# Another order of the steps in the loop body of a fused attention and FFN kernel

## The chip, the cores and the metric

One NeuronCore of one Trainium2 chip runs the whole program. The metric is the device time of one execution in microseconds (us). The engines are PE (TensorE), DVE (VectorE), ACT (ScalarE), POOL (GpSimd) and SP (SyncE, which here only issues DMAs).

## The reference

For 8 batches of 512 tokens with 256 features, one transformer layer with adaptive layer norm:

```
h = layernorm(x) * (1 + ca) + sa
c_q, c_kv = h @ w_dq.T, h @ w_dkv.T                      # 192 and 64 wide
q = concat(c_q @ w_uq.T, rope(c_q @ w_qr.T)); k = concat(c_kv @ w_uk.T, rope(h @ w_kr.T)); v = c_kv @ w_uv.T
x = x + ga * (softmax(q k^T / sqrt(80) + causal mask) v @ w_out.T)      # 16 heads, 16 + 64 wide
h = layernorm(x) * (1 + cb) + sb
logits = h @ gate_weight.T                               # 32 experts; the 8 best give weights of 8 groups
y = sum over groups g of w[t, g] * (silu(h @ gate_g) * (h @ up_g)) @ down_g
x = x + gb * y
```

The modulation vectors sa, ca, ga, sb, cb, gb come from a small matrix product for each batch.

## The kernel before

The batches are worked one after the other: a setup part, then the loop body for batches 0 to 6 (seven passes), then a last part for batch 7. The body is software-pipelined: a pass finishes batch b and already does the first part of batch b + 1. It is unrolled, so an engine never branches.

The work is cut into named steps, and a text gives their order. A step is `kind.digits`; the first digit is 0 for batch b and 1 for batch b + 1, the others are the group of four heads g (0 to 3) and the piece. Every engine walks the same text and does only its own part of each step, so the text fixes the order within each engine; between the engines semaphores alone decide. A change of the text is thus a change of up to five orders. The steps that matter here, with the lines of their instructions:

- `rope.bgth` (PE, L1053 to L1055, 6 matmuls of 128x512): the rope projection of keys (t = 0) or queries (t = 1) of group g, half h. `rotate` (DVE, L919) multiplies it with the table, `combine` (POOL, L590 and L591) adds the two halves, `hi` (ACT, L725) and `lo` (POOL, L597) split the result for the exact matmul.
- `kcon`, `qcon` (PE): content part of keys and queries; `kcon_hi`, `qcon_hi` (ACT, L731, L736), `kcon_lo`, `qcon_lo` (DVE, L925, L931); `move_k`, `move_q` (SP, L537, three DMAs each) put them into `cont`.
- `maxima.bgi` (PE, L1178 and L1183, row groups of 32): three steps for each group give products for the maximum of each row; `reduce` (DVE, L943) reads them, `shift` (PE, L1190) transposes the maxima, `shifted` (DVE, L950) puts them into `cont`. `shift` needs all three reductions of the group.
- `score.bgn` (PE, L1206), `exp` (ACT, L746), `clear` (POOL, L624: causal zeros), `value` (PE, L1222), `attn_out` (DVE, L958 to L967: transposes, division).
- `stats1`, `pow1`, `norm1`, `turn1`, `modulate1`, `low1`: layer norm of the next batch. The same with 2: layer norm ahead of the FFN. `turn` are the transposes on PE (L1114), `norm` four activations on ACT (L684), `pow` four small operations on POOL (L578 to L583), `low` is on DVE (L903).
- `latent`, `values`: the latent vectors and the values. `mix` (PE, L1234): output projection, and `mixed` (DVE, L977 and L981): residual and statistics. `wofold` (POOL, L607): gated output weights.
- `logits`, `turn_l`, `top`, `ex`, `top2`, `turn_w`, `wT`: routing. `gate`, `up`, `tanh`, `gated`, `upped`, `weigh`, `weighed`, `inner_hi`, `inner_lo`, `down`, `join`: the FFN. `loads`, `load_next`, `store`: transfers with HBM.
- `warm`: in the last part only, matmuls whose result nobody uses.

PE writes to seven PSUM banks in turn (`ring`, RING = 7) and a fixed bank `av` for the values. A `score` or `maxima` step takes four banks, most other PE steps one. A step that takes a bank waits until the step that had it seven places earlier in the order has been read. So the order also decides which reader a PE step waits for:

```python
def bank(b, part, place):
    return ring[(place if part == "setup" else NSETUP + b * NBODY + place) % RING]
```

A pass takes 150 places. In the order of before, `mix.00 mix.01 rope.1100 values.10 rope.1101 maxima.100 maxima.101 turn2.00 values.11 turn2.01` is PE's sequence at the end of the attention of batch b, and `score.012 maxima.021 maxima.022 turn1.10 turn1.11 value.011 shift.02` stands in its front half. `join.01` is DVE's last step of a pass and `hi.111` ACT's; `values.11` is done long before.

Of the kernel before, what the change touches and what calls it, by code (L numbers as in the profile page):

```python
# [84 lines left out]
reduce.010 combine.020 score.001 qcon_hi.01 qcon_lo.01 rope.0210 exp.001 maxima.011 rotate.0210 clear.001 rope.0211
reduce.011 maxima.012 rotate.0211 value.000 reduce.012 combine.021 value.001 score.002 kcon.01 exp.002 shift.01
rope.0300 kcon_hi.01 clear.002 hi.020 kcon_lo.01 rope.0301 shifted.01 move_k.02 hi.021 lo.020 stats1.1 value.002
move_q.02 score.010 lo.021 rotate.0300 rope.0310 rotate.0301 exp.010 attn_out.00 score.011 clear.010 rotate.0310
# [11 lines left out]
values_out.11 up.00 logits_copy.0 turn_l.0 gate.00 top.0 rotate.1110 up.01 tanh.00 rotate.1111 ex.0 gate.01 top2.0  # L100
gate.02 tanh.01 gated.00 turn_w.0 gated.01 up.02 wT.0 upped.00 tanh.02 upped.01 gate.03 wT_lo.0 weigh.00 weigh.01
weighed.00 up.03 gated.02 inner_hi.00 tanh.03 upped.02 gate.04 inner_lo.00 gated.03 weigh.02 tanh.04 gate.05 gated.04
weighed.01 up.04 tanh.05 upped.03 inner_hi.01 weighed.02 inner_lo.01 weigh.03 upped.04 weigh.04 inner_hi.02 up.05
gated.05 inner_lo.02 weighed.03 weigh.05 weighed.04 inner_hi.03 maxima.102 upped.05 inner_lo.03 down.00 weighed.05
# [1241 lines left out]
```

## Time and profile before

| | |
|---|---|
| Median of 3 runs | 1019.94 us (1018.78 to 1020.3) |
| The profiled execution | 1020.3 us |
| Its span, first to last instruction | 1018.6 us |
| Mean granted TensorE clock | 0.981 of full speed |
| Busy share: PE, PE weight loads, DVE, ACT, POOL | 95%, 69%, 67%, 42%, 49% |
| Setup, seven passes, last batch | 65 us, 831 us, 117 us, and 5 us to the end |

Busy time is the time in which an instruction of the engine is under way. Matmuls overlap: the next starts before the one ahead of it has ended, so what tells of PE's pace is the distance of the starts. A row of the timeline holds several instructions in a row of one line and kind; its first number is the start in us from the start of the span, the second the time from the first start to the last end, and `[0.69 <-DVE mcol L943]` says that the engine had been idle for 0.69 us and what released it.

### The profile page before, as it was taken

To read this page: it belongs to the slowest core of one execution; us is meant where nothing else is said; L and a number is where in the kernel's file an instruction comes from. 1 tells how busy PE (TensorE), PEld (TensorE's weight loads), DVE (VectorE), ACT (ScalarE), POOL (GpSimd) and SP (SyncE) were. 2 spreads that over 40 slices of the span, in tenths; PEclk is the share of its full clock that TensorE was granted. 3 is DMA by queue.
4 is the path that set the end of the run, shared out by engine and by line. 5 is a ranking of instruction groups with operands and counts; after the bars stand their busy time and mean duration, and the time that the engine had idled before them with its cause. 6 is when DMAs were issued, how large, how long until landed. Compare 5 with 4: busy or idle time off the path is not lost.

```text
span 1018.6 us, 23971 instructions
## 1 busy us (share of the span) xinstructions
PE 962.8 (95%) x9847; PEld 704.9 (69%) x9847; DVE 685.2 (67%) x1371; ACT 426.2 (42%) x780; POOL 496.8 (49%) x462
## 2 busy tenths in 40 slices
PE   5789999999999999999999999999999999998897
PEld 3546667766687677866777667866778667875566
DVE  5676767675776757667676758777576766766334
ACT  5234444264433634344442644245443445333332
POOL 2345454673545552663625644555526636356202
PEclk9889999999999999999999999999999999999999
DMA  6322010210102101200102101030002101011000
GB/s 205 81 87 84 33 62 2 75 63 2 63 1 95 43 11 53 73 33 33 63 2 73 64 2 63 7 99 33 33 33 73 49 17 63 1 53 64 2 1 21
DMA packets 37599, 48.73 MB, mean 48 GB/s; under 512 B 9386, under 2 KB 23210, under 8 KB 37490
## 3 DMA queue, kind: packets, MB, share of 16 engines
q1 hardware_dynamic: 37490, 47.20, 13.9%
q8 instruction: 78, 1.28, 0.5%
q14 instruction: 31, 0.25, 0.1%
HBM read 17.80 MB, written 4.21 MB: 22 GB/s over the span
## 4 chain that ended last, share of the span: by engine, by line
PE 75%; DVE 9%; ACT 6%; POOL 4%; issue 3%; DMA 2%; SPq 2%; POOLq 0%; DVEq 0%; ACTq 0%
PE ring L1206 15%; PE ring L1053 11%; PE ring L1054 9%; PE ring L1055 9%; PE ring L1178 7%; PE av L1222 7%; ACT pt L746 3%; DVE mcol L943 3%; PE ring L1283 2%; PE ring L1285 2%; PE ring L1284 2%; DVE prod L919 2%; PE ring L1190 2%; PE ring L1114 1%; SPq L537 1%
## 5 line engine op out<-in xcount | busy, mean ns | idle before, releaser
L746 ACT ACTIVATE pt<-ring 128x384 f32<-128x384 f32 (+1 forms) x384 | 171.0, 533 | 256.7 <-PE ring L1206 226.8
L943 DVE TENSOR_REDUCE mcol<-ring 128x1 f32<-128x128 f32 (+3 forms) x512 | 211.1, 482 | 47.8 <-PE ring L1183 47.2
L624 POOL TENSOR_SCALAR_AFFINE_SELECT pt<-pt 128x512 f32<-128x512 f32 x128 | 81.0, 646 | 215.4 <-ACT pt L746 215.4
L919 DVE TENSOR_TENSOR prod<-ring,table 128x1024 f32<-128x1024 f32 x128 | 154.5, 1217 | 44.4 <-PE ring L1055 40.1
L1206 PE MATMUL ring<-rows 32*128 32x512 f32 (+3 forms) x3072 | 172.2, 329 | 6.5 <-ACT pt L746 5.3
L1206 PEld LDWEIGHTS ring<-rows 32*128 32x128 f32 x3072 | 127.4, 184 | 53.4 <-issue 20.4
L597 POOL TENSOR_TENSOR rows<-prod,rows 128x1024 fp32r<-128x1024 f32 x64 | 152.6, 2390 | 17.3 <-ACT rows L725 16.4
L590 POOL TENSOR_TENSOR prod<-prod 128x512 f32<-128x512 f32 x64 | 82.0, 1281 | 87.2 <-DVE prod L919 86.6
L1178 PE MATMUL ring<-rows 32*128 32x512 f32 (+3 forms) x1024 | 89.9, 361 | 16.3 <-DMA cont<-h_lo 4.7
L725 ACT ACTIVATE rows<-prod 128x1024 fp32r<-128x1024 f32 x64 | 67.7, 1073 | 88.0 <-POOL prod L591 83.1
L1222 PE MATMUL av<-pt,vals 128*17 128x512 f32 (+3 forms) x1024 | 87.3, 447 | 4.3 <-POOL pt L624 4.3
L1178 PEld LDWEIGHTS ring<-rows 32*128 32x128 f32 x1024 | 49.6, 185 | 59.9 <-ACT pt L746 21.8
L615 POOL TENSOR_TENSOR pt_rounded<-pt,xn_rounded 128x512 fp32r<-128x512 f32 x16 | 20.7, 1297 | 138.4 <-ACT xn_rounded L765 138.4
L1206 PE MATMUL ring<-cont 32*128 32x512 f32 (+3 forms) x1024 | 83.3, 317 | 0.0
L591 POOL TENSOR_TENSOR prod<-prod 128x512 f32<-128x512 f32 x64 | 82.1, 1283 | 0.0
L1053 PE MATMUL ring<-h_hi,gu_lo 128*128 128x512 f32 x192 | 78.0, 406 | 0.0
L1054 PE MATMUL ring<-h_lo,gu_hi 128*128 128x512 f32 x192 | 75.8, 395 | 0.0
L1055 PE MATMUL ring<-h_hi,gu_hi 128*128 128x512 f32 x192 | 75.7, 394 | 0.0
L1053 PE MATMUL ring<-h_hi,wq_lo 128*128 128x512 f32 x160 | 69.3, 433 | 0.0
L1054 PE MATMUL ring<-h_lo,wq_hi 128*128 128x512 f32 x160 | 64.0, 400 | 0.0
L1055 PE MATMUL ring<-h_hi,wq_hi 128*128 128x512 f32 x160 | 63.8, 399 | 0.0
L1283 PE MATMUL ring<-dn_hi,pt_rounded 128*128 128x256 f32 x192 | 56.1, 292 | 1.3 <-POOL pt_rounded L615 1.3
(189 smaller groups left out, 1798.5 us busy)
## 6 DMA issues: line engine op xcount, KB each, us to landing
cont<-h_hi SPq DMA_DIRECT2D x96, 128.0 KB, 2.0
cont<-h_lo SPq DMA_DIRECT2D x96, 128.0 KB, 2.0
xn<-x_dram SPq DMA_DIRECT2D x8, 512.0 KB, 4.7
xr<-x_dram SPq DMA_DIRECT2D x8, 512.0 KB, 4.2
out_dram<-xr SPq DMA_DIRECT2D x8, 512.0 KB, 3.2
gate_bc<-gates_scratch SPq DMA_DIRECT2D x8, 256.0 KB, 4.4
pt<-wmod_dram SPq DMA_DIRECT2D x1, 1536.0 KB, 6.7
pt<-gup_t_dram SPq DMA_DIRECT2D x16, 96.0 KB, 2.5
```

The costliest lines, as they stand in the source:

```text
L590: pool.tensor_tensor(two[:, 1, :], one[:, 0, :], two[:, 1, :], ALU.subtract)
L591: pool.tensor_tensor(two[:, 0, :], two[:, 0, :], one[:, 1, :], ALU.add).then_inc(combined.sem, 1)
L597: pool.tensor_tensor(rows[:, par, t, 1, :, :], two, rows[:, par, t, 0, :, :].bitcast(F32), ALU.subtract)\
L746: sc.activation(pt[:, PT_AT[n] + h * w:PT_AT[n] + (h + 1) * w], ps[:, 0:w], ACT.Exp, scale=SCALE).then_inc(exp_ready.sem, 1)
L919: ve.tensor_tensor(prod[:, s % PROD, :, :], ps[:, :].unsqueeze(1).broadcast_to([P, 2, S]), table[:, :, :], ALU.mult).then_inc(rotated.sem, 1)
L943: last = ve.reduce_max(mcol[:, q, h * HR + ONE_ROW:h * HR + ONE_ROW + 1], ps[:, at:at + (q + 1) * P], AX_X)
L1053: pe.matmul(ps, wlo(c), xhi(c), start=c == 0, stop=False)
L1054: pe.matmul(ps, whi(c), xlo(c), start=False, stop=False)
L1055: last = pe.matmul(ps, whi(c), xhi(c), start=False, stop=c == EC - 1)
L1178: pe.matmul(places[h][:, at:at + (t + 1) * P], q[head, t * P:(t + 1) * P], k[head, 0:(t + 1) * P], start=p == 0 and at == 0, stop=False, s ...
L1206: last = pe.matmul(places[h][:, at:at + w], k[head, j * P:(j + 1) * P], q[head, q0:q0 + w], start=p == 0 and at == 0, stop=done, skip_grou ...
L1222: last = pe.matmul(av[HR * h:HR * h + VW, q0:q0 + w], vals[:, j, g % 2, (g // 2) * HG + h, :], pt[:, own:own + w], start=j == 0, stop=j == ...
```

## The change

The text BODY_ORDER, which is used for all seven passes, is replaced by another order of the same 260 steps. The orders of the setup and of the last batch stay. The diff, cut to the stretches of which the text below speaks:

```diff
 BODY_ORDER = """
-rope.0200 score.000 rotate.0200 load_next.1 rope.0201 exp.000 loads.0 maxima.010 rotate.0201 clear.000 qcon.01
...
-pow1.1 value.010 exp.011 maxima.020 combine.030 norm1.1 rope.0311 reduce.020 score.012 clear.011 rotate.0311
-maxima.021 combine.031 exp.012 move_q.03 maxima.022 hi.030 move_k.03 reduce.021 hi.031 clear.012 turn1.10 reduce.022
-turn1.11 lo.030 modulate1.10 value.011 modulate1.11 low1.10 shift.02 maxima.030 shifted.02 low1.11 value.012
-reduce.030 score.020 attn_out.01 score.021 exp.020 maxima.031 clear.020 exp.021 value.020 reduce.031 clear.021 lo.031
...
-kcon.10 rope.1011 attn_out.03 kcon_hi.10 wofold.0 qcon.10 rotate.1011 mix.00 qcon_hi.10 qcon_lo.10 combine.101
-kcon_lo.10 move_q.10 mix.01 mixed.00 move_k.10 hi.101 rope.1100 mixed.01 move_q.11 values.10 rope.1101 stats2.0
-values_out.10 rotate.1100 pow2.0 move_k.11 maxima.100 rotate.1101 norm2.0 maxima.101 reduce.100 combine.110 turn2.00
-values.11 modulate2.00 reduce.101 turn2.01 lo.101 rope.1110 modulate2.01 low2.00 rope.1111 hi.110 low2.01 logits.0
...
-inner_hi.04 reduce.102 inner_hi.05 inner_lo.04 inner_lo.05 lo.110 shift.10 join.00 down.01 combine.111 shifted.10
-hi.111 join.01 lo.111 store.0
+score.000 load_next.1 rope.0200 exp.000 maxima.010 rotate.0200 loads.0 rope.0201 reduce.010 clear.000 maxima.011 rope.0210 ...
+... maxima.012 qcon_hi.01 clear.001 qcon_lo.01 combine.021 value.000 reduce.012 score.002 shift.01 exp.002 move_k.02 value.001 shifted.01 stats1.1 score.010 ...
+... maxima.021 rotate.0310 clear.011 value.010 combine.030 reduce.021 score.012 norm1.1 rope.0311 exp.012 move_q.03 maxima.022 move_k.03 rotate.0311 clear.012 turn1.10 reduce.022 combine.031 turn1.11 value.011
+modulate1.10 modulate1.11 shift.02 value.012 shifted.02 hi.030 low1.10 score.020 hi.031 attn_out.01 maxima.030 exp.020 low1.11 wofold.0 score.021 reduce.030 clear.020 maxima.031 ...
+... qcon.10 ... value.031 lo.100 qcon_hi.10 latent_lo.1 value.032 qcon_lo.10 rope.1010 attn_out.03 move_q.10 rope.1011 rotate.1010 kcon.10 mix.00 kcon_hi.10 rotate.1011 kcon_lo.10 combine.101
+mix.01 mixed.00 move_k.10 rope.1100 move_k.11 mixed.01 hi.101 values.10 move_q.11 stats2.0 values_out.10 maxima.100 rotate.1100 pow2.0 lo.101 norm2.0 reduce.100 turn2.00 turn2.01 rope.1101 modulate2.00
+rope.1110 modulate2.01 low2.00 maxima.101 low2.01 rotate.1101 gate.00 rotate.1110 combine.110 gate.01 tanh.00 reduce.101 logits.0 ... maxima.102 ...
+... down.00 weighed.05 inner_lo.04 inner_hi.05 inner_lo.05 down.01 join.00 rotate.1111 combine.111 values.11 join.01 values_out.11 lo.110 hi.111 store.0 lo.111
```

PE's own order after it begins score.000, rope.0200, maxima.010; has maxima.020, rope.0301, score.011, rope.0310, maxima.021, value.010, score.012, rope.0311, maxima.022 in the front half; mix.00, mix.01, rope.1100, values.10, maxima.100, turn2.00, turn2.01, rope.1101, rope.1110, maxima.101, gate.00 in the middle; and rope.1111, weigh.05, down.00, down.01, values.11 at the end. On DVE rotate.1111 stands between join.00 and join.01.

## Rows read from the trace of the kernel before

**Rows 1.** The page, parts 1 (busy time) and 4 (chain that ended last).

```profile
PE 962.8 (95%) x9847; PEld 704.9 (69%) x9847; DVE 685.2 (67%) x1371; ACT 426.2 (42%) x780; POOL 496.8 (49%) x462
...
PE 75%; DVE 9%; ACT 6%; POOL 4%; issue 3%; DMA 2%; SPq 2%; POOLq 0%; DVEq 0%; ACTq 0%
```

**Rows 2.** Windows, passes 1, 2, 4, 6: stretch, us, busy by engine, PEclk, DMA.

```profile
187.67:306.11 118.44, 115.64 (x1220) 85.16 (x1219) 82.68 (x166) 51.32 (x95) 61.24 (x55) 0.99 0.13 44
306.11:423.34 117.23, 114.60 (x1220) 84.78 (x1219) 82.65 (x166) 51.31 (x95) 61.27 (x55) 1.00 0.13 44
...
541.90:658.98 117.08, 114.47 (x1221) 84.69 (x1220) 82.43 (x166) 51.30 (x95) 61.21 (x55) 1.00 0.13 44
...
777.83:896.31 118.48, 116.16 (x1220) 85.33 (x1219) 82.91 (x167) 51.72 (x95) 61.33 (x56) 0.99 0.13 44
```

**Rows 3.** Timeline of PE, pass 4, front half: start, us, line, operation, tiles.

```profile
575.51 1.34 PE L1178 MATMUL ring<-rows 32*128 32x384 f32 x7
...
578.92 1.09 PE L1114 MATMUL ring<-ident,xn 128*128 128x128 f32 x8
...
581.48 0.66 PE L1190 MATMUL ring<-ident,mcol 128*128 128x128 f32 x4 [0.69 <-DVE mcol L943]
582.07 0.76 PE L1178 MATMUL ring<-rows 32*128 32x512 f32 x8
...
583.07 0.84 PE L1222 MATMUL av<-pt,vals 128*17 128x256 f32 x16
...
587.03 0.62 PE L1206 MATMUL ring<-rows 32*128 32x384 f32 x5 [0.62 <-ACT pt L746]
```

**Rows 4.** Timeline of PE, pass 4, from mix.00 to turn2.00.

```profile
613.99 1.97 PE L1234 MATMUL av<-xn,room 128*128 128x256 f32 x8
615.79 1.89 PE L1234 MATMUL ring<-xn,room 128*128 128x256 f32 x8
617.33 0.58 PE L1053 MATMUL ring<-h_hi,wk_lo 128*128 128x512 f32 x1
...
619.39 0.39 PE L1053 MATMUL ring<-h_hi,wk_lo 128*128 128x512 f32 x1
...
620.99 0.73 PE L1178 MATMUL ring<-rows 32*128 32x512 f32 x8
...
624.01 0.66 PE L1114 MATMUL ring<-ident,xn 128*128 128x128 f32 x4 [0.20 <-ACT xn L684]
```

**Rows 5.** Timeline of DVE, pass 4: front half, then around mix.00.

```profile
582.17 0.75 DVE L950 SCALAR_TENSOR_TENSOR cont<-cont,cst,ring 128x512 fp32r<-128x512 f32 x1 [0.15 <-PE ring L1190]
...
587.32 0.71 DVE L967 STREAM_TRANSPOSE room<-room 128x512 f32<-128x512 f32 x1
...
613.13 0.71 DVE L967 STREAM_TRANSPOSE room<-room 128x512 f32<-128x512 f32 x1
613.77 1.18 DVE L919 TENSOR_TENSOR prod<-ring,table 128x1024 f32<-128x1024 f32 x1
...
615.48 0.67 DVE L925 TENSOR_TENSOR h_hi<-ring,h_hi 128x512 fp32r<-128x512 f32 x1
...
617.72 0.69 DVE L977 TENSOR_TENSOR xr<-xr,ring 128x512 f32<-128x512 f32 x1
```

**Rows 6.** Timeline of POOL, pass 4: pow2's first operation.

```profile
619.92 0.23 POOL L578 TENSOR_SCALAR small<-small 128x4 f32<-128x4 f32 x1 [2.39 <-DVE small L890]
```

**Rows 7.** Timeline of ACT, pass 4: norm2.

```profile
621.88 2.08 ACT L684 ACTIVATE xn<-xr,small 128x256 f32<-128x256 f32 x4 [1.64 <-POOL small L583]
```

**Rows 8.** Timeline of SP, pass 4: move_k.10.

```profile
617.57 1.74 SPq L537 DMA_DIRECT2D cont<-h_hi  x3
```

**Rows 9.** Timeline of PE, last batch: turn2.

```profile
977.45 1.09 PE L1114 MATMUL ring<-ident,xn 128*128 128x128 f32 x8 [2.42 <-ACT xn L684]
```

**Rows 10.** Windows, last batch: the stretch behind the transposes.

```profile
978.87:982.28 3.41, 3.41 (x10) 1.99 (x9) 1.39 (x2) 2.08 (x4) 0.00 (x0) 0.50 0.00 0
```

**Rows 11.** Timeline of ACT, end of pass 6: hi.111.

```profile
895.15 1.06 ACT L725 ACTIVATE rows<-prod 128x1024 fp32r<-128x1024 f32 x1 [6.88 <-POOL prod L591]
```

More of the change, by code:

```diff
@@ L83 @@
 BODY_ORDER = """
-rope.0200 score.000 rotate.0200 load_next.1 rope.0201 exp.000 loads.0 maxima.010 rotate.0201 clear.000 qcon.01
[L85 to L88, printed above, removed]
@@ L89 @@
-pow1.1 value.010 exp.011 maxima.020 combine.030 norm1.1 rope.0311 reduce.020 score.012 clear.011 rotate.0311
-maxima.021 combine.031 exp.012 move_q.03 maxima.022 hi.030 move_k.03 reduce.021 hi.031 clear.012 turn1.10 reduce.022
-turn1.11 lo.030 modulate1.10 value.011 modulate1.11 low1.10 shift.02 maxima.030 shifted.02 low1.11 value.012
-reduce.030 score.020 attn_out.01 score.021 exp.020 maxima.031 clear.020 exp.021 value.020 reduce.031 clear.021 lo.031
-maxima.032 value.021 reduce.032 score.022 shift.03 exp.022 rope.1000 shifted.03 clear.022 score.030 rotate.1000
@@ L94 @@
-value.022 rope.1001 exp.030 attn_out.02 score.031 rotate.1001 clear.030 combine.100 value.030 exp.031 score.032
-clear.031 latent.1 exp.032 rope.1010 hi.100 clear.032 latent_hi.1 value.031 lo.100 latent_lo.1 value.032 rotate.1010
-kcon.10 rope.1011 attn_out.03 kcon_hi.10 wofold.0 qcon.10 rotate.1011 mix.00 qcon_hi.10 qcon_lo.10 combine.101
-kcon_lo.10 move_q.10 mix.01 mixed.00 move_k.10 hi.101 rope.1100 mixed.01 move_q.11 values.10 rope.1101 stats2.0
-values_out.10 rotate.1100 pow2.0 move_k.11 maxima.100 rotate.1101 norm2.0 maxima.101 reduce.100 combine.110 turn2.00
@@ L99 @@
-values.11 modulate2.00 reduce.101 turn2.01 lo.101 rope.1110 modulate2.01 low2.00 rope.1111 hi.110 low2.01 logits.0
[L100 to L103, printed above, removed]
@@ L104 @@
-gated.05 inner_lo.02 weighed.03 weigh.05 weighed.04 inner_hi.03 maxima.102 upped.05 inner_lo.03 down.00 weighed.05
-inner_hi.04 reduce.102 inner_hi.05 inner_lo.04 inner_lo.05 lo.110 shift.10 join.00 down.01 combine.111 shifted.10
-hi.111 join.01 lo.111 store.0
+score.000 load_next.1 rope.0200 exp.000 maxima.010 rotate.0200 loads.0 rope.0201 reduce.010 clear.000 maxima.011 rope.0210 rotate.0201 reduce.011 kcon.01 combine.020 rope.0211 kcon_hi.01 rotate.0210 score.001 rotate.0211 qcon.01 exp.001 kcon_lo.01 maxima.012 qcon_hi.01 clear.001 qcon_lo.01 combine.021 value.000 reduce.012 score.002 shift.01 exp.002 move_k.02 value.001 shifted.01 stats1.1 score.010 hi.020 move_q.02 clear.002 hi.021 lo.020 value.002 rope.0300 exp.010 attn_out.00 lo.021 maxima.020 rotate.0300 rope.0301 reduce.020 pow1.1 score.011 clear.010 rotate.0301 rope.0310 exp.011 maxima.021 rotate.0310 clear.011 value.010 combine.030 reduce.021 score.012 norm1.1 rope.0311 exp.012 move_q.03 maxima.022 move_k.03 rotate.0311 clear.012 turn1.10 reduce.022 combine.031 turn1.11 value.011 modulate1.10 modulate1.11 shift.02 value.012 shifted.02 hi.030 low1.10 score.020 hi.031 attn_out.01 maxima.030 exp.020 low1.11 wofold.0 score.021 reduce.030 clear.020 maxima.031 exp.021 value.020 reduce.031 clear.021 lo.030 maxima.032 value.021 reduce.032 score.022 lo.031 shift.03 exp.022 rope.1000 shifted.03 clear.022 score.030 rotate.1000 value.022 rope.1001 exp.030 attn_out.02 score.031 rotate.1001 clear.030 value.030 exp.031 score.032 clear.031 combine.100 latent.1 exp.032 qcon.10 hi.100 clear.032 latent_hi.1 value.031 lo.100 qcon_hi.10 latent_lo.1 value.032 qcon_lo.10 rope.1010 attn_out.03 move_q.10 rope.1011 rotate.1010 kcon.10 mix.00 kcon_hi.10 rotate.1011 kcon_lo.10 combine.101 mix.01 mixed.00 move_k.10 rope.1100 move_k.11 mixed.01 hi.101 values.10 move_q.11 stats2.0 values_out.10 maxima.100 rotate.1100 pow2.0 lo.101 norm2.0 reduce.100 turn2.00 turn2.01 rope.1101 modulate2.00 rope.1110 modulate2.01 low2.00 maxima.101 low2.01 rotate.1101 gate.00 rotate.1110 combine.110 gate.01 tanh.00 reduce.101 logits.0 tanh.01 hi.110 gated.00 maxima.102 gated.01 logits_copy.0 turn_l.0 reduce.102 up.00 gate.02 top.0 up.01 tanh.02 ex.0 top2.0 up.02 gate.03 gated.02 turn_w.0 upped.00 tanh.03 shift.10 upped.01 wT.0 gate.04 gated.03 wT_lo.0 gate.05 tanh.04 upped.02 shifted.10 weigh.00 gated.04 tanh.05 weigh.01 weigh.02 up.03 gated.05 weighed.00 weighed.01 weigh.03 inner_hi.00 weigh.04 up.04 upped.03 inner_hi.01 inner_lo.00 weighed.02 weighed.03 up.05 inner_hi.02 inner_lo.01 upped.04 inner_hi.03 inner_lo.02 rope.1111 upped.05 weighed.04 inner_lo.03 weigh.05 inner_hi.04 down.00 weighed.05 inner_lo.04 inner_hi.05 inner_lo.05 down.01 join.00 rotate.1111 combine.111 values.11 join.01 values_out.11 lo.110 hi.111 store.0 lo.111
```

## The prediction

> **What bounds the kernel now.** I read the page first: TensorE (PE) is busy for 95% of the span, and the chain that ended last runs 75% on PE [rows 1]. So the thing to look at is PE's own order, and where it stands still inside it. The windows come next, one for each pass of the loop body [rows 2]. The passes 1 to 6 run from 187.67 to 896.31 us, so 708.64 / 6 = 118.11 us each. They are of two kinds: two passes have a mean granted clock of 1.00 and take 117.23 and 117.08, the other four have 0.99 and take (708.64 - 234.31) / 4 = 118.58. I work on the pass from 541.90 to 658.98, which is undisturbed (117.08), and put the clock in afterwards.
>
> Then PE's timeline of that pass. In the front half [rows 3] PE waits for banks of the ring: the second and third quarter of the row maxima stand back to back and take 578.92 - 575.51 = 3.41 us, where a maxima step that waits for nothing takes 1.00 (582.07 to 583.07). Then 0.69 before shift.02, and 0.62 inside score.021. At the turn to the FFN [rows 4] PE does mix.00 (1.80), mix.01 (1.54), rope.1100 with values.10 (2.06), rope.1101 (1.60), maxima.100 and maxima.101 with a short wait (3.02), and reaches the transposes turn2.00 at 624.01. The other engines' timelines show what had to be done by then [rows 5 to 7]: the residual add and its statistics on DVE (from 617.72), four small operations on POOL (from 619.92), and four activations on ACT, which end at 621.88 + 2.08 = 623.96. The transpose starts 0.05 us after that. So in the order of before this chain, 624.01 - 617.72 = 6.29 us long, is covered by PE's own work to within 0.20 us. That is the place to watch.
>
> **The change, part by part.** No instruction is added or taken away; each engine gets the same steps in another order. So every cost is a wait, or a neighbour. All times below are of one pass.
>
> *Front half, up to mix.00: -0.9.* Score.012 and rope.0311 now stand between maxima.021 and maxima.022, and maxima.021 is parted from maxima.020. VectorE (DVE), which reads these banks for the row maxima, keeps pace, and the 3.41 - 2.00 = 1.4 us go, with some 0.4 of smaller waits (-1.8). Against that: score.010 follows shift.01 with only value.001 between. In before a shift step's transposes begin at 581.48 and the next user waits for a 0.75 us operation on DVE (582.17 to 582.92 [rows 3, 5]), 1.44 in all, where value.001 and the shift cover 1.2: +0.3. The same pair, shift.02 and score.020 with value.012 between, costs +0.3. The 0.69 before shift.02 stays: it hangs on the reductions of maxima.022 as before. Score.020, maxima.030, score.021 and maxima.031 stand in one row, and low1.11 is behind attn_out.01 (some 2.2 us on DVE: two transposes of 0.71, row 587.32 [rows 5], and two smaller operations), while the second bank of maxima.030 is that of low1.11. I worked the banks through: maxima.030 waits 1.3, score.021 0.65, maxima.031 0.4, together 2.35, where before loses some 1.8 there (read off the same timeline; the 0.62 is one part of it): +0.55. Qcon.10 goes ahead of the values steps: -0.2. Others nothing. Sum -0.95, taken as -0.9. Bounds: -1.8 (none of the new waits) and +0.5 (they come to double). The moves of keys and queries for maxima.020 have their own cover: they start when score.002 is full, and need some 3.4 us for each of the two, of which the last overlaps; PE has score.010, value.002 and rope.0300 to do. Between nothing and +1.2; I take nothing.
>
> *Mix.00 to turn2.00: +0.7, with less in it.* Here the change takes rope.1101 and maxima.101 from ahead of turn2 and puts them behind. I count from the end of attn_out.03's last transpose on DVE, 613.13 + 0.71 = 613.84 [rows 5], which releases mix.00. In before turn2.00 starts 10.17 later. In after DVE has both rotations (1.2 each, row 613.77) and kcon_lo.10 (0.67, row 615.48) between that transpose and mixed.00. They end at +3.0. From there two chains start. One: the keys' move starts when kcon_lo is done, and in before maxima.100 (620.99) starts 3.4 us after the move's first issue (617.57 [rows 8]), so +6.5, where PE, coming from mix.00 (+0.15), mix.01, rope.1100 and values.10, is there at +5.6: it waits 0.9. Two: mixed.00 begins at +3.0 and takes 1.6, mixed.01 at +4.6, and the 6.29 us chain puts turn2.00 at +10.9. PE is through with maxima.100 at +7.5 and waits 3.4 us. What is queued behind turn2 on PE (rope.1101, rope.1110, maxima.101, the gates) could run and does not, as the transposes stand ahead of it. So +0.7 to turn2.00, and PE idle for 4.3 us on the way. Bounds: if mixed.00 were not late, +10.3 instead of +10.9; if POOL's four operations came behind its combine step, +1. Neither changes the sign.
>
> *Turn2.00 to the end of the pass: +2.4.* Behind turn2 now come the two steps taken from ahead of it: rope.1101 (1.4, as full-array steps follow each other here, row 617.33 less values.10) and maxima.101 (0.8, the distance of the head rows), +2.2. The maxima and shift steps that stood beside down.00 move into the gates: +0.2 of changes between row-group and full-array work, by rope.1101 taking 1.60 ahead of maxima.100 and 1.4 elsewhere. Weighed.05 and inner_lo.05 follow the last weigh step more closely, and down.00 waits some 0.3 for its last part; values.11 (0.5) moves from here to the end of the same part. With what closes up, +2.4; bounds +1.7 and +3.2.
>
> Sum without the clock: -0.9 + 0.7 + 2.4 = +2.2, so 119.3 us.
>
> **The clock.** In the last batch, whose order is not touched, PE stands idle 2.42 us ahead of the same transposes [rows 9], and right after them the granted clock is 0.50 (1.2 GHz) for 3.41 us [rows 10]. In before, four of six passes lose 118.58 - 117.16 = 1.42, in the front half, where the crowded maxima steps and the transposes stand: 0.95 a pass. In after, the idle time ahead of turn2 is 3.4 us and 0.9 before it, so I put in one fall for each pass, at 1.3, as some of it passes in the transposes. The fall of the front half I take as gone with the waits there. Net 1.3 - 0.95 = +0.35.
> The Trainium skill, TensorE: Matmul & The Clock Gate, Part 1, says that the throttled state is the default and that activity releases it; by that rule the fall comes behind the idle time, and the pass is 120.6 with it, against 119.3 without. The row of the last batch agrees.
>
> Sum for a pass: +2.2 + 0.35 = +2.55. Seven passes (the first taken like the others): 17.9. The last batch begins with maxima.010, which needs hi.111. In before it ends at 896.21 [rows 11], just ahead of that step. In after rotate.1111 (1.2) stands behind join.00 and combine.111 (2.5) behind that, which makes it some 1.4 later than now, of which values.11 covers 0.5: +1.0. In the other passes two steps stand ahead of maxima.010 and hide it. Together 18.9. The profiled execution took 1020.3 (its span of 1018.6 and 1.7 around it), the median of three is 1019.94: 1039.2 by the one, 1038.8 by the other.
>
> **Rivals.** (a) As forecast, clock falls at turn2 alone: 1032 to 1044, chance 0.43. (b) The wait is there but the clock never falls: 7 x (2.2 - 0.95) + 1.0 = +9.8, 1030; with the front better than I think, 1024. For it: the passes' own falls come in four of six only. 0.20. (c) The clock falls twice a pass, at turn2 and in the front half as now: 7 x 3.5 to 3.9, 1046 to 1049. For it: the front still has waits of 3 us around the transposes turn1. 0.16. (d) Faster: the front half clears wholly. Its mechanism is that DVE, with the reductions spread, is never behind there, so that the 3.75 us of waits which I leave in it (0.3, 0.3, 0.8, 2.35) go. With no fall of the clock that is 2.2 - 0.95 - 3.75 = -2.5 a pass, 1004. It decides from 1.25 us a pass on without a fall, from 2.55 on with one. Against it: score.021 waits for the exponentials of score.020 in either order, and low1.11 is behind attn_out.01. 0.13. (e) The gains in front and the loss at turn2 cancel within 0.2%: 0.06. A rest of 0.02 is slower by another way.
> The Trainium skill, Perfetto Trace Analysis, Identifying the Most-Contended Engine, says that matmul busy time is no measure of the distance from the roofline, and to go by the share of weight loads. That is 69% here [rows 1], which would leave an order much room to win; it is a word for (d). What the rows show is that a full-array step goes on as fast as its matmuls do (rope.1101 in 1.60), so I give it no more than that.
>
> About 0.2% (2 us) is what a measurement of this kernel can tell from no change. Slower by more: 0.43 + 0.20 + 0.16 + 0.02 = 0.81; within 0.06; faster 0.13. The range for 8 in 10 runs from 1020 to 1049: it takes in (b) and most of (c), and leaves out (d). The forecast's own range is 1032 to 1044.
>
> **What would show it.** Right: in each pass PE idle ahead of L1114 with ACT L684 as releaser, some 3.4 us; a shorter one ahead of L1178 released by the DMA into cont; clock at 0.5 just after; maxima.021 and .022 at 1.0 or less each; a wait of maxima.030 on DVE h_lo L903. Wrong: an idle time ahead of L1114 under 1 us, or passes under 117 us. It would be wrong if DVE reached mixed.00 earlier than the end of kcon_lo allows, or if the front's waits are not those I listed.

## The result and the profile after

The kernel after takes 1059.87 us (median of 4 runs, 1059.55 to 1064.37), the kernel before beside it 1019.36 (1016.39 to 1020.3): ratio 1.0411, 95% interval 1.0373 to 1.0449. The forecast was 1038.8 in a range of 1020 to 1049. The direction was right and the size was half of what came: the profiled execution's span went from 1018.6 to 1058.4 us, +39.8 where +18.9 was forecast. All line numbers are 22 lower than in before (the transposes L1114 are L1092, ACT's L684 is L662).

The page of after, parts 1 and 4, against [rows 1]:

```profile
PE 971.2 (92%) x9847; PEld 718.1 (68%) x9847; DVE 682.9 (65%) x1371; ACT 425.2 (40%) x780; POOL 497.0 (47%) x462
...
PE 71%; DVE 12%; ACT 5%; issue 5%; POOL 4%; DMA 1%; SPq 1%; POOLq 0%; DVEq 0%; ACTq 0%
```

Same instructions, a longer span. PE's busy time rose by 8.4 us though it does the same matmuls; its clock is at half for longer, as the windows below show. The rest of the 39.8, 31.4 us, is idle time. The view of waits for PE says where (us in total, times, longest):

```profile
PE ring L1092 <- ACT xn L662: 24.6, 9, 3.2
...
PE ring L1156 <- DVE h_lo L881: 6.6, 7, 1.0
PE ring L1156 <- DMA cont<-h_lo: 6.5, 3, 4.7
PE ring L1168 <- DVE mcol L921: 6.2, 7, 1.2
...
PE ring L1156 <- DMA cont<-h_hi: 3.9, 7, 0.6
```

In before the first of these lines reads 3.6 us. The forecast pattern is there: seven waits of 3 us at turn2, seven of 0.6 for the DMA into cont, seven of 0.95 for h_lo (the 6.5 us for `cont<-h_lo` hold one wait of 4.7). PE's timeline at turn2 in pass 3, against [rows 4]:

```profile
513.13 1.89 PE L1212 MATMUL av<-xn,room 128*128 128x256 f32 x8
514.86 1.89 PE L1212 MATMUL ring<-xn,room 128*128 128x256 f32 x8
516.40 0.58 PE L1031 MATMUL ring<-h_hi,wk_lo 128*128 128x512 f32 x1
516.82 0.39 PE L1032 MATMUL ring<-h_lo,wk_hi 128*128 128x512 f32 x1
517.05 0.39 PE L1033 MATMUL ring<-h_hi,wk_hi 128*128 128x512 f32 x1
...
519.21 0.74 PE L1156 MATMUL ring<-rows 32*128 32x512 f32 x8 [0.60 <-DMA cont<-h_hi]
...
523.32 1.97 PE L1092 MATMUL ring<-ident,xn 128*128 128x128 f32 x8 [3.08 <-ACT xn L662]
524.95 0.78 PE L1031 MATMUL ring<-h_hi,wk_lo 128*128 128x512 f32 x1
525.52 0.63 PE L1032 MATMUL ring<-h_lo,wk_hi 128*128 128x512 f32 x1
525.95 0.63 PE L1033 MATMUL ring<-h_hi,wk_hi 128*128 128x512 f32 x1
```

The matmuls of rope.1100 start 0.23 us apart, those of rope.1101 0.43. DVE and POOL and ACT in the same stretch, against [rows 5 to 7]:

```profile
512.09 0.71 DVE L945 STREAM_TRANSPOSE room<-room 128x512 f32<-128x512 f32 x1
512.73 2.31 DVE L897 TENSOR_TENSOR prod<-ring,table 128x1024 f32<-128x1024 f32 x2
514.97 0.68 DVE L903 TENSOR_TENSOR h_hi<-ring,h_hi 128x512 fp32r<-128x512 f32 x1
515.56 0.67 DVE L955 TENSOR_TENSOR xr<-xr,av 128x512 f32<-128x512 f32 x1
...
517.05 0.67 DVE L955 TENSOR_TENSOR xr<-xr,ring 128x512 f32<-128x512 f32 x1
```

```profile
519.23 0.23 POOL L556 TENSOR_SCALAR small<-small 128x4 f32<-128x4 f32 x1 [1.58 <-DVE small L868]
```

```profile
521.20 2.07 ACT L662 ACTIVATE xn<-xr,small 128x256 f32<-128x256 f32 x4 [1.89 <-POOL small L561]
```

Mixed.00 starts 2.76 us behind the end of the transpose (512.80 to 515.56), and from the second residual add to turn2 it is 523.32 - 517.05 = 6.27 us, where before had 6.29. The windows of after, passes 1, 2, 4 and 6, then two stretches at turn2 (passes 3 and 4) and one at the start of the last batch (stretch, us, busy time by engine, PEclk, DMA):

```profile
197.21:318.63 121.42, 115.11 (x1219) 86.31 (x1219) 82.15 (x167) 51.14 (x94) 61.29 (x56) 0.99 0.13 43
318.63:440.74 122.11, 115.74 (x1220) 86.76 (x1219) 82.51 (x167) 51.11 (x94) 61.23 (x56) 0.97 0.13 42
563.22:684.30 121.08, 114.78 (x1220) 86.12 (x1219) 82.09 (x167) 51.12 (x94) 61.29 (x56) 0.99 0.13 43
809.21:934.23 125.02, 115.83 (x1219) 86.75 (x1219) 83.34 (x168) 52.82 (x96) 63.17 (x57) 0.97 0.12 41
522.20:529.03 6.83, 5.71 (x18) 4.85 (x19) 3.08 (x5) 3.83 (x7) 1.26 (x1) 0.50 0.02 9
645.08:648.49 3.41, 2.76 (x11) 2.57 (x12) 0.26 (x2) 2.12 (x5) 0.79 (x1) 0.50 0.00 0
935.21:938.62 3.41, 3.41 (x14) 2.31 (x14) 2.87 (x5) 0.00 (x0) 2.43 (x2) 0.50 0.35 97
```

The passes 1 to 6 take (934.23 - 197.21) / 6 = 122.84 us (before 118.11). The clock falls to 1.2 GHz at turn2 in every pass, for 6.83 us in most and 3.41 in some. I had put in 3.41 for each. Behind the setup the clock is at half for 61.7 us of after's span, and for 26.1 of before's. The last of these lines is a fall that the prediction did not have at all: PE stands idle 1.86 us ahead of the last batch's first step.

### The profile page after: what moved, and what is told of

Its sections match the earlier page's. It is cut to its first block, busy times and chain, and to the rows that moved or that the text cites. A ratio compares the mean times of both kernels' runs of the same rounds, so it can differ in the third digit from the quotient of the medians.

```text
span 1058.4 us, 23971 instructions
## 1 busy us (share of the span) xinstructions
PE 971.2 (92%) x9847; PEld 718.1 (68%) x9847; DVE 682.9 (65%) x1371; ACT 425.2 (40%) x780; POOL 497.0 (47%) x462
## 3 DMA queue, kind: packets, MB, share of 16 engines
q8 instruction: 78, 1.28, 0.5%
## 4 chain that ended last, share of the span: by engine, by line
PE 71%; DVE 12%; ACT 5%; issue 5%; POOL 4%; DMA 1%; SPq 1%; POOLq 0%; DVEq 0%; ACTq 0%
PE ring L1184 15%; PE ring L1031 12%; PE ring L1032 10%; PE ring L1033 10%; PE ring L1156 6%; PE av L1200 5%; PE ring L1261 2%; DVE mcol L921 2%; PE ring L1262 2%; PE ring L1263 2%; ACT xn L662 2%; DVE prod L897 2%; PE ring L1168 2%; PE ring L1092 1%; ACT pt L724 1%
## 5 line engine op out<-in xcount | busy, mean ns | idle before, releaser
L897 DVE TENSOR_TENSOR prod<-ring,table 128x1024 f32<-128x1024 f32 x128 | 154.5, 1217 | 63.7 <-PE ring L1033 61.7
L1184 PE MATMUL ring<-rows 32*128 32x512 f32 (+3 forms) x3072 | 177.6, 331 | 7.6 <-DVE mcol L921 2.5
L1156 PE MATMUL ring<-rows 32*128 32x512 f32 (+3 forms) x1024 | 77.9, 359 | 22.3 <-DVE h_lo L881 6.6
L749 ACT ACTIVATE pt<-ring 128x512 f32<-128x512 f32 x48 | 28.7, 598 | 109.6 <-PE ring L1033 109.6
```

The source lines that it names most:

```text
L897: ve.tensor_tensor(prod[:, s % PROD, :, :], ps[:, :].unsqueeze(1).broadcast_to([P, 2, S]), table[:, :, :], ALU.mult).then_inc(rotated.sem, 1)
L1156: pe.matmul(places[h][:, at:at + (t + 1) * P], q[head, t * P:(t + 1) * P], k[head, 0:(t + 1) * P], start=p == 0 and at == 0, stop=False, s ...
L1184: last = pe.matmul(places[h][:, at:at + w], k[head, j * P:(j + 1) * P], q[head, q0:q0 + w], start=p == 0 and at == 0, stop=done, skip_grou ...
```

## The experiments

Every kernel was measured beside the kernel before; ratios are to that. "Profiled" is the one execution that left a trace, and "mean pass" is that of its passes 1 to 6 (before 118.11, after 122.84). The profiled execution can lie 10 us and more from the median of its kernel. "Long" is the number of its seven passes in which one multiply on DVE takes 2.66 us in place of 0.42, which e11 explains (before: none). A diff with a name of an engine shows that engine's order alone.

| run | us, median | ratio, 95% interval | profiled, us | mean pass | long |
|---|---|---|---|---|---|
| after | 1059.87 | 1.0411 (1.0373 to 1.0449) | 1060.12 | 122.84 | 0 |
| e1 two rope steps ahead of turn2 | 1084.5 | 1.0655 (1.0622 to 1.0687) | 1068.63 | 124.47 | 1 |
| e2 idle time at turn2 filled | 1056.71 | 1.0379 (1.0326 to 1.0432) | 1049.45 | 121.61 | 1 |
| e3 low1.11 earlier | 1065.28 | 1.0469 (1.0426 to 1.0511) | 1056.73 | 122.19 | 1 |
| e4 rope.0200 first | 1077.58 | 1.0582 (1.0533 to 1.063) | 1071.38 | 124.62 | 5 |
| e5 only the front half | 1029.9 | 1.0159 (1.0095 to 1.0223) | 1028.12 | 119.59 | 3 |
| e6 only the rest | 1052.88 | 1.034 (1.0317 to 1.0362) | 1053.94 | 121.79 | 0 |
| e7 only the first quarter | 1050.94 | 1.0337 (1.0303 to 1.0371) | 1049.96 | 121.81 | 1 |
| e8 idle time filled at two places | 1054.62 | 1.0363 (1.0341 to 1.0385) | 1054.74 | 123.20 | 4 |
| e9 before with one step moved | 1042.92 | 1.021 (1.0176 to 1.0244) | 1045.99 | 121.43 | 0 |
| e10 the ends mended | 1059.28 | 1.0366 (1.0334 to 1.0398) | 1073.97 | 126.12 | 7 |
| e11 front half, lo.021 moved | 1024.95 | 1.0069 (1.0047 to 1.0091) | 1024.87 | 118.51 | 0 |
| e12 all but PE's order mended | 1055.72 | 1.0352 (1.0328 to 1.0375) | 1057.21 | 122.88 | 0 |

### Which half of the change costs the time (e5, e6)

e5 has after's order up to mix.00 (PE), mixed.00 (DVE), hi.101, combine.101 and move_k.10, and before's from there on; e6 is the other way about.

> On every engine the order of after up to the output projection (TensorE up to mix.00, DVE to mixed.00, ACT to hi.101, POOL to combine.101, SP to move_k.10), and from there the order of before. Theory W (the loss lies behind mix.00): front as in after, 0.2 to 0.3 us a pass longer than in before (72.98 against 72.69), the rest as in before, 45.4 us a pass: between 1018 and 1026. Rival F (the front of after brings clock falls of its own, as one in pass 5 of after): up to 2.7 us a pass more, 1026 to 1040.

> The other half: the order of before up to the output projection on every engine, then the order of after. Theory W: from mix.00 to the end of a pass 49.9 us as in after instead of 45.4, 4.5 a pass; in the first pass 2.7 more, since the split of the down weights rides on inner_hi.00; 1 to 2 at the first step of the last batch: 1053 to 1058. Rival F: the two halves share the loss about equally, 1035 to 1045.

Measured: 1029.9, in the range of rival F, and 1052.88, at the lower end of theory W. Against the kernel before beside them (1018.33) the rest costs 34.6 us and the front 11.6, together somewhat more than the whole change's 40.5; so about three quarters of the loss lie behind mix.00. From turn2 to down.00, and from there to the end of the pass, e5 takes 25.90 and 9.25 us, as before does (26.12 and 9.18), and e6 29.93 and 9.39, nearly as after (30.21 and 9.46). But the front half alone was not the gain I had booked either: its pass without a fall takes 117.6 (passes 4 and 5 of e11), where before has 117.08. Three passes of e5 lose 2 us more at score.011, which e11 explains, and two of the passes 1 to 6 have a fall of the clock in the front half.

### Is it the order at turn2 itself (e1)

```diff
 PE: maxima.100
+rope.1101 rope.1110
 turn2.00 turn2.01
-rope.1101 rope.1110
 maxima.101
```

> The kernel after, with rope.1101 and rope.1110 moved on TensorE from behind turn2.01 to ahead of turn2.00; nothing else. Theory W (the wait ahead of the transposes turn2 is the main loss, and it brings the fall of the clock): the two steps take 1.4 us each at full clock, so the idle time of 3.1 us before turn2.00 shrinks to about 0.3; and the clock, which falls behind it in all seven passes and makes turn2.00, turn2.01, rope.1101 and rope.1110 together about 2 us longer, stays up. Together 4.8 us a pass, 34 us: about 1026. Theory C (the clock falls because of the transposes and the row-group steps around them, not because of the idle time): only the 2.8 us go, 20 us: about 1040. Theory D (the work behind turn2 is bound by the layer norm chain through DVE and ACT anyway, so that the wait comes back at gate.00): 1055 or more.

Measured: 1084.5, slower than after; the profiled execution, 1068.63, is the fastest of its six. This is nearest to theory D, at another place: the wait at turn2 is down to 0.14 us, and maxima.101 now stands still instead (PE's timeline of e1, pass 4):

```profile
647.80 0.74 PE L1156 MATMUL ring<-rows 32*128 32x512 f32 x8 [0.56 <-DMA cont<-h_hi]
...
657.42 1.00 PE L1156 MATMUL ring<-rows 32*128 32x384 f32 x5 [3.98 <-DVE prod L897]
```

Maxima.101 needs banks that rotate.1101 empties, and on DVE rotate.1101 stands behind low2.01, which waits for ACT and for turn2. The clock's fall went along: it comes behind maxima.101 in all seven passes, and gate.00 and gate.01 take 2.73 and 2.44 us in pass 4 where after has 1.50 and 1.40. So one step's place on PE does not cover the 3 us. Whether DVE's order changed with it would, no run here tried.

### What the idle time does to the clock (e2, e8)

e2 is after with 12 matmuls, whose results nothing uses, in turn2.00's bank ahead of its wait; e8 adds three more ahead of shift.02's wait.

```diff
 (turn2.00, body)
+ps = take_bank(pe, b, part, step)
+12 x pe.matmul(ps[:, :], gu_hi[:, 0, 0:P], wq_hi[:, 0, 0:S])
 wait(pe, normed[i], b, ahead, 0)
```

> The kernel after, with 12 matmuls of 128x512 whose result nobody uses issued by TensorE into the bank of turn2.00 while it waits for norm2.0; the order is untouched, and the wait for the norm stays. Theory W: the wait stays (turn2.00 starts as late as before) but the clock does not fall behind it, which gives back about 2 us a pass, 14 us: about 1046. Theory C: the clock falls as before, 1060. If the matmuls, 12 x 0.24 = 2.9 us in an idle time of 3.1, run over, 1060 or a little more with the clock at full.

> The kernel after with unused matmuls in two places: 12 in the bank of turn2.00 while it waits, and 3 in the bank of shift.02 while it waits for the reductions (0.83 us idle). Theory: what the order costs with the clock up. Passes of 119.7 us (those without a fall in the run with one filling), first pass 127.5, head and last batch as there: a span near 1037, 1039 in all. Rival: the 3 matmuls do not keep the front from falling, as its waits at maxima.030 and score.021 come after them: 1047 to 1060, as with one filling.

Measured: 1056.71 and 1054.62. At turn2 it is as theory W says: the clock no longer falls there, and turn2 to down.00 takes 28.11 us in e2 (28.10 in e8) where after takes 30.21: 2.1 a pass for the clock alone. The gap is still there, full of matmuls (mix.00 to turn2 takes 10.21 us, in after 10.20), so nothing else changed there. Windows of e2, passes 1 and 4:

```profile
194.82:314.63 119.81, 116.41 (x1231) 87.06 (x1230) 82.06 (x167) 51.14 (x94) 61.30 (x56) 1.00 0.13 43
557.00:680.02 123.02, 118.73 (x1231) 88.51 (x1230) 82.08 (x167) 51.16 (x94) 61.30 (x56) 0.97 0.12 42
```

The first is the pass of after without any fall: 119.81. The second has one in the front half, at score.021 and maxima.031, which costs 2.8 us up to value.032. In e2 three of the passes 1 to 6 have it and in after one, and that takes back 0.9 of the 2.1 us a pass. The three matmuls more of e8 did not remove it: 8.94 us from score.020 to value.020 on the mean, 9.02 in e2, 8.29 without a fall. What makes the front's fall come or stay away is open.

Theory W had the time at 1046; the profiled execution of e2 took 1049.45, the others up to 1062.02. They have no trace, but their mean granted clocks, 0.977 to 0.984, are no lower than the 0.977 of the profiled one, so the clock is not what they lose by. The long multiply, which four passes of e8's profiled execution have, would be enough for it; that is not shown.

The prediction weighed what the Trainium skill, TensorE: Matmul & The Clock Gate, Part 1, says: the throttled state is the default, and activity releases it. The traces agree at turn2: with the array kept busy through the wait, the granted clock stays at 1.00.

### The front half's waits (e3, e7, e9, e4)

e3: low1.11 stands ahead of attn_out.01 on DVE.

> The kernel after, with low1.11 moved on DVE from behind attn_out.01 to ahead of it; nothing else. Theory B (the second bank of maxima.030 waits for low1.11): its wait of 0.95 us a pass goes, some of it coming back as a wait for the exponentials of score.020 (fourth bank of maxima.030): between 0.3 and 0.95 us a pass, so 1053 to 1058. Rival: the stretch from score.020 to value.020 is bound by ACT's exponentials and DVE's reductions whichever comes first, so the stretch stays at 8.3 us and the time at 1060; attn_out.01 comes 0.7 later and may even hold up reduce.030: 1061 to 1064.

Measured: maxima.030's wait for h_lo goes from 0.95 to 0.59 and has another releaser, ACT's exponentials; score.020 to value.020 falls by 0.33 (8.29 to 7.96), not by the whole. So the wait and its releaser are as theory B has them, and the gain is at the bottom of its range. The mean pass of the profiled execution is 0.65 us shorter than after's, but the median, 1065.28, is not lower, and the runs spread over 15.6 us; what the unprofiled ones lose is open. The normalising multiply of attn_out.01 now takes 0.79 us in place of 0.42 in the passes 1 to 6, beside wofold on POOL (see e11).

e7: after's order up to turn1.10, and before's behind it.

> The order of after up to the transposes turn1.10 alone (TensorE to maxima.022, DVE to reduce.022, ACT to exp.012, POOL to the end of its combine.031 and clear.012), and from there the order of before. That stretch took 36.34 us in after against 37.17 in before, and it holds the parting of maxima.021 and maxima.022. Theory P (the parting gives a real gain that the later parts of after hide): 0.8 us a pass and, as the crowded steps ahead of turn1 go, the front fall of the clock too, another 0.9: 1007 to 1014. Rival: the waits come back between turn1.10 and value.020, 1018 to 1022; score.000 as first step may add waits at the head of the first pass, 1 to 2.

Measured: 1050.94, outside the ranges of both theories. Start to turn1.10 takes 36.70 us (before 37.17), and from turn1.10 by way of score.020 to value.020 7.14 + 8.17 = 15.31 (before 5.31 + 6.35 = 11.66). So a gain of 0.5 costs 3.7 one stage later. Two lines of e7's waits show up to 2 us of it a pass, ahead of maxima.030 and of score.020, and in three of the passes 1 to 6 the clock falls behind them:

```profile
PE ring L1156 <- issue: 5.7, 6, 1.1
...
PE ring L1184 <- DVE h_lo L881: 4.2, 8, 0.9
```

Before has 0.4 us for the first and nothing for the second. (`issue` means that the view shows nothing which PE waited for.)

e9: the one move in the kernel before that should have had the gain by itself.

```diff
 PE (before): rope.0311
-score.012
 maxima.021
+score.012
 maxima.022
```

> The kernel before with one step of TensorE in another place: score.012 stands between maxima.021 and maxima.022 (in before it stands ahead of maxima.021). Nothing else of the change. Theory P (the one gain of the change in front is that the crowded row maxima are parted, and it can be had without the rest): the stretch from the start of a pass to turn1.10 falls by 0.8 to 1.5 us, later stretches keep their length, and the clock falls of the front half, 3.41 us at half speed in four passes, thin out (another 0.95 a pass): 1003 to 1012 us. Theory Q (as in the run with only the first quarter of the order, what is won there is paid back at score.020 and maxima.030, whose banks and operands come from DVE): start to turn1.10 falls, turn1.10 to score.020 and the next rise by as much: 1017 to 1023 us.

Measured: 1042.92. Both theories fell. Start to turn1.10 did not fall by 0.8 to 1.5 us but rose by 2.3 (37.17 to 39.48), and the clock falls became more: it is at half for 62.0 us in place of 26.1. PE's timeline of e9, pass 2:

```profile
347.33 1.08 PE L1184 MATMUL ring<-rows 32*128 32x256 f32 x13 [0.75 <-DVE prod L897]
...
350.55 0.61 PE L1156 MATMUL ring<-rows 32*128 32x256 f32 x12 [0.63 <-ACT pt L724]
...
356.65 0.74 PE L1156 MATMUL ring<-rows 32*128 32x512 f32 x8 [2.06 <-DMA cont<-h_hi]
```

The banks go round in PE's order. The step that moves takes the banks of other predecessors, here for its third that of rope.0311, which DVE empties only after reduce.020. Then the softmax of score.012 is late, then maxima.022 and the reductions. In passes 2 and 5, where the clock stays up until then, maxima.030 also waits 2.1 us for the last move of the keys, which starts 38.7 us into pass 2 and 36.0 into pass 4 of before; in the others the clock falls at score.012. The crowded maxima of [rows 3] look like lost time, but PE's order alone does not win it.

e4: rope.0200 ahead of score.000, as in before.

> The kernel after, with rope.0200 moved on TensorE to ahead of score.000, as in the kernel before; nothing else. Theory S (score.000 as first step of a pass meets in the first pass what the setup has not finished; start of the body 67.75 us instead of 65.43, waits of 1.4 to 1.6 us in each of score.000 and maxima.010): 2 to 4 us go from the first pass, none from the others: 1056 to 1058. Rival: rotate.0200 and the first reductions run late in the first pass whatever stands first, since other engines set its start: 1060.

Measured: 1077.58, above both theories; theory S fell. The body does start earlier (64.24 us), but maxima.010 now stands still inside for DVE's rotation in each of the passes 1 to 6 (some 0.65 us, its step 2.08 us long in place of 1.04), pass 0 takes 134.6 us with a wait of 4.49 at the same step, and five of seven passes also have the long multiply.

### The long multiply (e11)

e11 is e5 with one step of POOL moved.

```diff
 POOL (e5): clear.002
-lo.020 lo.021 pow1.1
+lo.020 pow1.1 lo.021
```

> The run with only the change's front half, with one step of POOL moved: lo.021 stands behind pow1.1, so that it can't start together with attn_out.00's normalising multiply on DVE. Theory L (the 2.07 us that score.011 lost in passes 3, 4 and 5 of that run come from the multiply, which takes 2.67 us in place of 0.42 when lo.021 starts at the same time): the multiply takes 0.42 in all passes, score.011 loses nothing in any, the mean pass is 118.3 to 119.0, the time 1022 to 1028 us. Rival (the long multiply has another cause, such as the transfers of the next batch): it takes 2.67 in some passes here too, and the time stays at 1028 to 1032.

Measured: 1024.95, mean pass 118.51, and the multiply takes 0.42 or 0.43 us in all passes. Theory L holds. DVE, then POOL, in pass 5 of e5:

```profile
688.82 0.25 DVE L938 RECIPROCAL small<-room 128x16 f32<-128x16 f32 x1
689.10 2.67 DVE L941 TENSOR_TENSOR room<-room,small 128x256 f32<-128x256 f32 x1
```

```profile
686.76 4.74 POOL L575 TENSOR_TENSOR rows<-prod,rows 128x1024 fp32r<-128x1024 f32 x2
```

The second of the two POOL operations is lo.021, from 689.10 on, and takes 2.39. In pass 4 of after the two start 6 ns apart (DVE, then POOL), and there DVE wins:

```profile
586.67 0.42 DVE L941 TENSOR_TENSOR room<-room,small 128x256 f32<-128x256 f32 x1
```

```profile
586.68 2.68 POOL L575 TENSOR_TENSOR rows<-prod,rows 128x1024 fp32r<-128x1024 f32 x1
```

So one of the two takes its own time and the other nearly that plus the winner's: 0.42 and 2.68, or 2.67 and 2.39. Which one wins can't be told from the starts in the trace: in pass 4 of after DVE's is 6 ns ahead and DVE wins, in pass 3 of e5 it is 7 ns ahead and DVE loses. And in e11, where lo.021 comes later, both take their own (DVE, then POOL):

```profile
688.31 0.42 DVE L941 TENSOR_TENSOR room<-room,small 128x256 f32<-128x256 f32 x1
```

```profile
690.48 2.40 POOL L575 TENSOR_TENSOR rows<-prod,rows 128x1024 fp32r<-128x1024 f32 x1
```

The Trainium skill, SBUF — State Buffer, Who interferes with whom, says that a VectorE instruction with two inputs in SBUF contends with a GpSimd instruction that reads SBUF, and that the port pair which the two share is an exclusive lock. The trace agrees: 2.67 us, where lo.021's own 2.39 and the multiply's 0.42 make 2.81. It agrees in small too: where wofold runs on POOL as the multiply starts, the multiply takes 0.79 us (e3) or 0.90 (attn_out.03 in before).

### The ends (e10, e12)

e10 is after with two edits outside the steady pass, e12 has two more.

```diff
 DVE (e10, e12): ... weighed.05
+rotate.1111
 join.00
-rotate.1111
 join.01
 ACT, pass 0 (e10, e12): copy dn -> dn_hi
-with inner_hi.00
+with tanh.00
 ACT (e12): inner_hi.05
-values_out.11 hi.111
+hi.111 values_out.11
 POOL (e12): lo.020
-lo.021 pow1.1
+pow1.1 lo.021
```

> The kernel after with two edits outside the steady pass: on DVE rotate.1111 stands ahead of join.00, and the once-only split of the down weights' high part rides on ACT's tanh.00 in place of inner_hi.00 in pass 0. Theory E (the part of the miss that lies outside the passes 1 to 6 is a late hi.111 for the last batch and a late dn_hi in pass 0): the wait of the last batch's first maxima step falls from 1.9 us to under 0.5, the stretch down.00 to the end of pass 0 falls by 2 to 3 us, the rest stays: 1053 to 1057 us. Rival: the two waits have other causes (something else is as late), both stay within 0.5 us, and the time is within 2 us of the kernel after's 1059.9.

> The kernel after with everything taken away that lies outside TensorE's own order in a pass: lo.021 on POOL behind pow1.1 (as in the run on the lock), the once-only split of the down weights on tanh.00, rotate.1111 ahead of join.00 on DVE, and now also hi.111 ahead of values_out.11 on ACT (in the run on the ends hi.111 was then held up by values_out.11, which waits for values.11 at the very end of PE's part). Theory E2: the wait ahead of the last batch's first maxima step falls from 1.86 us to under 0.5, down.00 to the end of pass 0 is 9.2, the multiply of attn_out.00 takes 0.42 us in every pass, and what is left is the steady pass, 119.7 without a fall and 121 to 123 with the falls at turn2: 1048 to 1056 us. Rival: the last batch's first step waits for something else again (over 1.5 us), and the time is that of the kernel after, 1057 to 1062.

Measured: e10 1059.28 (its profiled execution, 1073.97, is the longest of its four, and the multiply takes 2.66 to 2.68 us in all of its seven passes). The half about pass 0 holds: down.00 to the end of pass 0 takes 9.16 us, after 11.76. The half about the last batch fell: its first step still waits 1.74. ACT's timeline at that place in e10:

```profile
949.08 0.60 ACT L695 ACTIVATE vals<-ring 128x512 f32<-128x512 f32 x1 [7.67 <-PE ring L1132]
949.58 1.05 ACT L703 ACTIVATE rows<-prod 128x1024 fp32r<-128x1024 f32 x1
```

Hi.111 was no longer late because of rotate.1111; it stood behind values_out.11, and that waits for values.11, which the change has put at the very end of PE's part. In e12, ACT and then PE:

```profile
929.31 1.06 ACT L703 ACTIVATE rows<-prod 128x1024 fp32r<-128x1024 f32 x1 [4.42 <-POOL prod L569]
932.58 0.60 ACT L695 ACTIVATE vals<-ring 128x512 f32<-128x512 f32 x1 [2.20 <-PE ring L1132]
```

```profile
932.41 0.73 PE L1156 MATMUL ring<-rows 32*128 32x512 f32 x8
```

No wait is left, and down.00 to the end of pass 6 takes 9.14 us (after 11.07). E12's median is 1055.72, as theory E2 expected, and its mean pass of 122.88 is after's. So some 4 us of the median's loss were at the ends and in the long multiply, which e12 takes away together, and what remains is mainly the steady pass. No kernel here beats before; the nearest is e11.

## Why the prediction had the direction and half the size

The forecast and the measurement by the same terms, in us (spans). A pass of after without a fall is e2's pass 1, 119.81.

| term | forecast | measured | how measured |
|---|---|---|---|
| order, six passes | 13.2 | 16.4 | 6 x (119.81 - 117.08) |
| clock, six passes | 2.1 | 10.6 | (737.02 - 718.86 - 1.93) less (708.64 - 702.48 - 0.51) |
| first step of the last batch | 1.0 | 1.4 | 1.93 - 0.51 |
| pass 0 | 2.55 | 7.2 | 129.46 - 122.24 |
| last batch | 0 | 1.9 | 119.16 - 117.29 |
| start of the body | 0 | 2.3 | 67.75 - 65.43 |
| sum | 18.9 | 39.8 | |

In the second line 737.02 and 708.64 are the six passes, 718.86 and 702.48 six passes without a fall, 1.93 and 0.51 what pass 6 ends later by. The 20.9 us that the forecast lacks are, rounded, 8.5 of the clock, 3.2 of the order, and 9.3 at the ends.

**Turn2, right but for 0.4 us.** The wait, its releaser, its length (3.4 forecast, 3.1 to 3.2 measured), the wait ahead of maxima.100 (0.9, measured 0.6) and the chain of 6.29 us all came. From the end of attn_out.03 to turn2 it was 10.5 us against 10.9, so mix.00 to turn2 costs +0.1 to +0.3 and not +0.7. Turn2 to the end costs 37.22 - 34.97 = +2.25, forecast +2.4.

**The front half, wrong in sign.** Forecast -0.9, measured +0.2 (72.31 to mix.00 against 613.99 - 541.90 = 72.09). Start to turn1.10 gains 0.8 where I had 1.5. The crowded maxima did clear: maxima.021 and maxima.022 take 0.80 and 0.97 us in pass 4, where before has 1.54 and 1.87, so 1.6 of the 1.8 came. But shift.01 and value.001 cost 0.4 (forecast 0.3), score.012 0.2, and several steps 0.1 each, which I had put at nothing. Turn1.10 to value.020 loses 4.22 + 8.29 - 4.92 - 6.31 = 1.28 where I had 0.85. PE's timeline in after, pass 4, against [rows 3]:

```profile
602.12 0.63 PE L1168 MATMUL ring<-ident,mcol 128*128 128x128 f32 x4 [0.84 <-DVE mcol L921]
...
606.88 0.73 PE L1156 MATMUL ring<-rows 32*128 32x512 f32 x7 [0.95 <-DVE h_lo L881]
...
608.84 0.61 PE L1184 MATMUL ring<-rows 32*128 32x384 f32 x5 [0.38 <-DVE mcol L921]
```

The waits ahead of maxima.030 (0.95) and in score.021 (0.38) are at the listed places, shorter than listed (1.3 and 0.65), and the steps score.021 and maxima.031 take as long as in before. The sum missed by the many small costs, not by a large one. E7 and e9 show that the two parts of the order tried by themselves do not win it: each pays it back in waits for DVE and ACT.

**The clock, the step that failed.** It was booked at +0.35 a pass: "one fall for each pass, at 1.3, as some of it passes in the transposes", less 0.95 for the front's. Measured it is 10.6 / 6 = +1.8. I took the length and the price of a fall from one row of the last batch [rows 10], where the idle time was 2.42 us. The price for that length was right: in passes 1 and 4, where the clock is at half for 3.41 us, turn2 to down.00 takes 29.71 and 29.43 us, 1.6 and 1.3 more than e2's 28.11. The length was wrong: in the other five passes it is 6.83 us, and in those of them that the mean takes in (2, 3, 5 and 6) the stretch is 2.3 to 2.7 longer. On the mean of passes 1 to 6 e2 prices the fall at 2.1. What decides between the two lengths is open; it is not the wait alone, which is 3.21 us in pass 1 and 3.08 to 3.13 in the others. The front's falls, which I took as gone, remain in part (pass 5 of after has one, 2.8 us in score.020 to value.032), and e2 has more of them. By the rivals it went past (c), which had two falls a pass at 3.5 to 3.9 us: the measured passes 1 to 6 are 4.7 longer, and 1046 to 1049 left out what lies outside them.

**Outside the steady pass, 9.3 us not seen: terms that I put at nothing.** I took pass 0 like the others and the last batch as untouched. Pass 0 loses 2.6 us because the once-only split of the down weights rides on inner_hi.00, which the change puts later (e10, e12); an order's first time round was never read. It has clock falls too, at its start and at turn2. The last batch's 1.9 us are three things. The fall behind the 1.86 us of idle time at its first step costs 1.5: rope.0200 takes 2.93 us there and 1.67 in e12, and score.000 0.3 more. A second fall, near maxima.030, lasts 6.83 us where before's lasts 3.41, some 0.8 (e12 has it alone: 118.10 us against 117.29 in before). And turn2 gives back 0.5, as the fall of [rows 10] does not come in after, behind a wait of 2.45 us. Nor does the wait alone bring the first fall: in e2 PE stands idle 1.84 us at the same place, the clock stays at 1.00, and rope.0200 takes 1.67. What decides is open. I had seen that wait but counted it for itself alone, without the clock behind it, and without values_out.11 ahead of hi.111 on ACT. The start of the body lies between 64.2 and 69.0 in the kernels run, by orders that do not touch the setup; of these 2.3 us the cause is open.

Open too: which order of PE and DVE together would cover the 3 us at turn2 (e1 has PE's half alone), and when the front's fall comes.

## What to carry to other kernels

A wait on the engine that sets the end is to be priced with the clock behind it, and as a range: here the 3.1 us wait cost 1.3 to 2.7 us more in slow matmuls, 2.1 on the mean, and the one row that I took the price from showed the shorter fall. The same wait at the last batch's start (1.84 to 1.86 us) and at its turn2 (2.42 to 2.45) was followed by a fall in one kernel and by none in another. Where steps take buffers in a ring, a step's place decides which reader it waits for; moving one on one engine shifts the wait unless the reader's order moves too (e1, e4, e9). Read an order's first and last time round by themselves, with what is done there once.

## What the runs showed of the hardware

The multiply of two operands in SBUF on DVE (128x256, f32) and a 128x1024 operation on POOL that start within 33 ns of each other do not overlap: one of them takes 2.67 us in place of 0.42, or 2.68 in place of 2.40. In before lo.021 starts 3.4 us ahead of the multiply in every pass and they never meet. In the change's order they start together in every pass, and who wins differs from pass to pass and from run to run (none of seven lost by DVE in after's profiled execution, three in e5, seven in e10), at 2 us each. The runs of e5 lie within 13.5 us, those of e11, whose order differs by this alone, within 4.8.

The same wait can be followed by falls of the clock of different length, or by none. Behind waits of 3.1 to 3.2 us at turn2 the clock is at half for 6.83 us in five passes of after and for 3.41 in two. In e6 the waits there are 1.2 to 2.0 us (with 1.4 to 2.3 ahead of maxima.100), and a fall follows in every pass too. In the last batch's turn2 before has one behind 2.42 us and after none behind 2.45. With the wait filled by unused matmuls (e2, e8) none comes at turn2 in any of the seven passes.
